# Another order of the steps in the periods without tiles, a lag of 47 tiles instead of 48, and a group's eight dispatch stores in one run on GpSimd

**Profile.** The page is one execution under the profiler, slowest core; times in us unless marked ns, Lnnn a source line. Parts: engine busy times, 40 slices in busy tenths (PEclk is TensorE's granted clock), DMA queues, the critical chain, the costliest instruction groups (busy, mean ns, idle before and its releaser), DMA issues.

```text
span 807.0 us, 24010 instructions
## 1 busy us (share of the span) xinstructions
PE 718.1 (89%) x5035; PEld 564.6 (70%) x5068; DVE 587.5 (73%) x2843; ACT 591.2 (73%) x1426; POOL 537.0 (67%) x553
## 2 busy tenths in 40 slices
PE   5787799999999999999999999999999989499930
PEld 5777777777777777777777777777777656366620
DVE  6788888887878787878787878787887634056636
ACT  3566588888888888888888888888888646267720
POOL 2044557777777777777777777777777777566730
PEclk9999999999999999999999999999999979699965
DMA  8612233333333333333333333333322222499958
GB/s 293 221 51 84 75 102 96 101 106 101 103 104 85 96 101 102 102 102 105 102 105 102 105 105 102 105 102 106 93 79 80 77 80 80 159 295 319 307 178 353
DMA packets 77890, 104.10 MB, mean 129 GB/s; under 512 B 15760, under 2 KB 52624, under 8 KB 77440
## 3 DMA queue, kind: packets, MB, share of 16 engines
q1 hardware_dynamic: 56208, 59.06, 26.4%
q0 software_dynamic: 17008, 35.90, 12.3%
q10 hardware_dynamic: 4608, 8.39, 2.7%
HBM read 57.97 MB, written 45.32 MB: 128 GB/s over the span
## 4 chain that ended last, share of the span: by engine, by line
PE 64%; issue 8%; DMA 7%; POOL 6%; DVE 6%; SPq 1%; DVEq 1%; ACT 0%; POOLq 0%
PE bH L597 23%; PE bO L608 12%; PE bE L501 11%; PE bXH L589 6%; PE bXH L585 4%; POOL expert_rows L469 3%; PE bR L529 3%; POOL dispatched L455 2%; PE bE L513 2%; DMA xg<-dispatched 2%; DMA dispatched<-hx,slot 2%; DMA al_h2T<-expert_rows 1%; PE bT L489 1%; PE bE L521 1%; DMA sel_lk<-expert_rows 1%
## 5 line engine op out<-in xcount | busy, mean ns | idle before, releaser
L469 POOL DMA_INDIRECT expert_rows<-yo,xg x271 | 277.3, 1023 | 101.7 <-issue 76.9
L455 POOL DMA_INDIRECT dispatched<-hx,slot x256 | 252.9, 988 | 136.5 <-issue 80.3
L597 PE MATMUL bH<-w,xh 128*128 x542 | 282.5, 603 | 3.6 <-issue 1.3
L608 PEld LDWEIGHTS bO<-w3s,xh 128*128 128x128 f32 x1084 | 163.1, 193 | 139.0 <-issue 137.6
L1036 DVE TENSOR_TENSOR hid<-sl,bH 128x256 f32<-128x256 f32 x271 | 112.2, 415 | 125.9 <-ACT sl L712 116.4
L608 PE MATMUL bO<-w3s,xh 128*128 x1084 | 168.8, 279 | 2.6 <-ACT yo L716 1.5
L708 ACT ACTIVATE xh<-bXH 128x384 f32<-128x384 f32 (+1 forms) x274 | 132.0, 482 | 40.8 <-PE bXH L589 31.5
L712 ACT ACTIVATE sl<-bH 128x256 f32<-128x256 f32 x271 | 103.6, 382 | 70.9 <-PE bH L597 66.3
L501 PE MATMUL bE<-sc,hT 128*128 128x128 f32 x1024 | 140.0, 281 | 1.3 <-ACT sc L636 1.0
L501 PEld LDWEIGHTS bE<-sc,hT 128*128 128x128 f32 x1024 | 127.7, 196 | 3.7 <-ACT sc L636 2.4
L716 ACT ACTIVATE yo<-bO,xg 128x128 f32<-128x128 f32 x271 | 99.6, 367 | 23.3 <-PE bO L608 9.6
(11 more groups left out here) (117 smaller groups left out, 867.0 us busy)
## 6 DMA issues: line engine op xcount, KB each, us to landing
xg<-dispatched SPq DMA_DIRECT2D x271, 65.0 KB
xall<-in_x SPq DMA_DIRECT2D x32, 256.0 KB
adji<-in_adj_t SPq DMA_DIRECT2D x32, 256.0 KB
sc<-expert_rows SPq DMA_DIRECT2D x16, 512.0 KB
out_x<-xall ACTq DMA_DIRECT2D x32, 256.0 KB
expert_rows<-yo,xg POOLq DMA_INDIRECT x271
w<-in_w SPq DMA_DIRECT2D x1, 4096.0 KB, 15.0
dispatched<-hx,slot POOLq DMA_INDIRECT x256
```

Source lines behind the costliest of these rows:

```text
L455: nc.gpsimd.indirect_dma_start(out=xs[:, :], out_offset=bass.IndirectOffsetOnAxis(ap=slot[b][:, n:n + 1], axis=0), in_=hx[b][:, n * ROW:(n ...
L469: nc.gpsimd.indirect_dma_start(out=y[:, :], out_offset=bass.IndirectOffsetOnAxis(ap=xg[o % RING][:, D:D + 1].bitcast(U32), axis=0), in_=yo ...
L597: nc.tensor.matmul(bH[h_ % 2][:, :], xh[h_ % 2][:, 0:P], w12[:, bass.ds(e * (2 * HID), 2 * HID)], start=True, stop=True).then_inc(s_hp, 1)
L608: last = nc.tensor.matmul(bO[:, 0:D], xh[(c - 1) % 2][:, (1 + h) * P:(2 + h) * P], w3s[:, bass.ds(e * (2 * D) + h * D, D)], start=(h == 0) ...
```

**Old kernel.**

| what | before |
|---|---|
| median of 3 runs | 812.22 us (809.46 to 814.4) |
| the profiled execution, time and span | 808.74 us, 807.0 us |
| busy of the span: TensorE, VectorE, ScalarE, GpSimd | 89%, 73%, 73%, 67% |
| mean granted clock of TensorE | 0.958 of full speed |
| GpSimd: `expert_rows` stores, `dispatched` stores | 271 of 1023 ns, 256 of 988 ns |
| chain that ended last: TensorE, idle issue, DMA, GpSimd, VectorE | 64%, 8%, 7%, 6%, 6% |

**Task.**

```python
n = layernorm(x)                                       # per row
e_k = leaky((n * a_k) @ n.T)          k = 0..3         # per graph, 128x128
alpha = sigmoid(where(adj == k + 1, e_k, -big))
x = x + alpha @ n + bias
h = layernorm(x)
logits = h @ gate_w + gate_b                           # 16 experts
p, idx = top_k(softmax(logits), 2);  p = p / sum(p)
out = x + sum over c in 0, 1 of p[c] * ((silu(h @ w1[idx[c]]) * (h @ w2[idx[c]])) @ w3[idx[c]])
```

**Modification.** The lag is 47 tiles, so that the first tile comes in the last slot of the sixth period and only five periods use `FIRST_ORDER`, which is now written out by itself. A group's D0 to D3 stand together, two periods behind the group, where D2 and D3 stood one period later than D0 and D1; the pads' store and the append of a group's tiles to the list also move one period forward. Groups 0 and 1 append nothing, and group 2's append covers all three. In the first groups OUT and T2 write to banks that the tiles don't use yet. The weights are loaded in four parts, one in each of the first four LOAD steps.

```diff
-LAG = 6
+TLAG = 47
+ALONE = TLAG // TPG
+OWN_OUT, OWN_T2 = 5, 4
+WPARTS = 4
+NO_LIST = 2
...
-        ORDER = [("F", 0), ("T1", 0), ("LISTB", 3), ("X1", 1), ("MIX", ALL), ("NY", 1), ("LOG", 2), ("EVA", 0), ("D2", 3),
-                 ("F", 1), ("LOAD", 0), ("E0", 0), ("EVB", 0), ("NB", 1), ("MIX", 8), ("D3", 3), ("PADS", 3),
-                 ("F", 2), ("E1", 0), ("EVC", 0), ("LG", 2), ("RA", 2), ("CP0", 0), ("MIX", ALL), ("HX", 2),
-                 ("F", 3), ("E2", 0), ("CP1", 0), ("MIX", ALL), ("H2A", 1),
-                 ("F", 4), ("E3", 0), ("PREF", 2), ("CP2", 0), ("MIX", ALL), ("GT", 2), ("H2B", 1), ("ADJ", -1),
-                 ("F", 5), ("CP3", 0), ("SLOT", 2), ("MIX", ALL), ("H1A", -1),
-                 ("F", 6), ("T2", 1), ("LIST", 2), ("MIX", ALL), ("MASK", -1), ("TANH", 0), ("D0", 2),
-                 ("F", 7), ("OUT", 0), ("LROW", 2), ("NX", -2), ("MIX", ALL), ("H2T", 1), ("H1B", -1), ("D1", 2)]
-
-        FIRST_ORDER = [step for step in ORDER if step[0] != "F"]
-        for at in range(len(FIRST_ORDER) - 1, -1, -1):
-            if FIRST_ORDER[at][0] in ("T1", "E0", "E1", "E2", "E3", "T2", "LROW"):
-                FIRST_ORDER.insert(at, ("WARM", 10))
+        ORDER = [("F", 0), ("T1", 0), ("LOG", 2), ("EARLY", 3), ("X1", 1), ("MIX", 14), ("NY", 1), ("LOAD", 0), ("EVA", 0),
+                 ("F", 1), ("LG", 2), ("EV1", 0), ("EV2", 0), ("E0", 0), ("NB", 1), ("MIX", 4),
+                 ("F", 2), ("E1", 0), ("EV3", 0), ("RA", 2), ("HX", 2), ("CP0", 0), ("MIX", ALL),
+                 ("F", 3), ("CP1", 0), ("E2", 0), ("H2A", 1),
+                 ("F", 4), ("E3", 0), ("PREF", 2), ("CP2", 0), ("GT", 2), ("H2B", 1), ("MIX", ALL), ("ADJ", -1),
+                 ("F", 5), ("CP3", 0), ("SLOT", 2), ("MIX", ALL), ("H1A", -1), ("D0", 2), ("D1", 2), ("D2", 2), ("D3", 2),
+                 ("F", 6), ("LIST", 2), ("MIX", 4), ("T2", 1), ("PADS", 2), ("MIX", 8), ("TANH", 0),
+                 ("F", 7), ("H2T", 1), ("OUT", 0), ("LROW", 2), ("NX", -2), ("H1B", -1), ("MASK", -1), ("LISTB", 2),
+                 ("MIX", 8)]
+
+        FIRST_ORDER = [("EVA", 0), ("WARM", 10), ("T1", 0), ("LOAD", 0), ("EARLY", 3), ("X1", 1), ("MIX", ALL), ("LOG", 2),
+                       ("NY", 1), ("LG", 2), ("EV1", 0), ("EV2", 0), ("NB", 1), ("E0", 0), ("MIX", 8), ("E1", 0), ("CP0", 0),
+                       ("EV3", 0), ("HX", 2), ("MIX", 2), ("CP1", 0), ("ADJ", -1), ("E2", 0), ("MIX", ALL), ("MIX", ALL),
+                       ("H2A", 1), ("RA", 2), ("E3", 0), ("PREF", 2), ("GT", 2), ("CP2", 0), ("MIX", ALL), ("CP3", 0),
+                       ("SLOT", 2), ("H2B", 1), ("MIX", 6), ("LIST", 2), ("H1A", -1), ("D0", 2), ("D1", 2), ("D2", 2), ("D3", 2),
+                       ("TANH", 0), ("T2", 1), ("MIX", 8), ("PADS", 2), ("MASK", -1), ("H2T", 1), ("WARM", 10), ("OUT", 0),
+                       ("H1B", -1), ("NX", -2), ("MIX", ALL), ("LROW", 2), ("LISTB", 2)]
...
-            sp.dma_start(w12[:, :], w12d).then_inc(s_w, 16)
-            sp.dma_start(w3s[:, :], w3d).then_inc(s_w, 16)
+
+            def load_weights(i):
+                for size, into, of in ((2 * HID, w12, w12d), (2 * D, w3s, w3d)):
+                    lo, hi = i * (E // WPARTS) * size, (i + 1) * (E // WPARTS) * size
+                    sp.dma_start(into[:, lo:hi], of[:, lo:hi]).then_inc(s_w, 16)
...
-                if step == "LROW":
+                if step == "LROW" and not alone(s, u, NO_LIST):
...
+                    if alone(s, u, NO_LIST):
+                        dve.sem_inc(s_li, LI)
+                        dve.sem_inc(s_list, 1)
+                    else:
+                        chains.append(append(u, b, isinstance(s, int) and u == GROUPS - 1))
```

More of the change, by code:

```diff
@@ L242, in build @@
-        FIRST_ORDER = [step for step in ORDER if step[0] != "F"]
-        for at in range(len(FIRST_ORDER) - 1, -1, -1):
-            if FIRST_ORDER[at][0] in ("T1", "E0", "E1", "E2", "E3", "T2", "LROW"):
-                FIRST_ORDER.insert(at, ("WARM", 10))
-        LAST_S = (TILES - 1 + DEPTH + TPG * LAG) // (2 * TPG)
-        def walk(fn, s, first, last):
+        ORDER = [("F", 0), ("T1", 0), ("LOG", 2), ("EARLY", 3), ("X1", 1), ("MIX", 14), ("NY", 1), ("LOAD", 0), ("EVA", 0),
[7 more added lines that the diff above has]
+                 ("MIX", 8)]
@@ L250, in walk @@
+        AT_START = ("ADJ", "MASK", "H1A", "H1B", "NX", "WARM", "MIX", "F")
+        LAST_S = (TILES - 1 + DEPTH + TLAG) // (2 * TPG)
+        def walk(fn, s, first, last, done):
             for b in range(2):
-                for step, back in (FIRST_ORDER if last < LAG // 2 else ORDER):
+                for step, back in (FIRST_ORDER if 2 * last + b < ALONE else ORDER):
                     if step == "F":
-                        c = TPG * (b - LAG) + back
+                        c = TPG * b + back - TLAG
@@ L261, in walk @@
                     lo, hi = 2 * first + at, 2 * last + at
+                    if first == last:
+                        if (step, lo) in done:
+                            continue
+                        done.add((step, lo))
                     if hi >= 0 and lo < GROUPS:
@@ L267, in program, with entries, alone @@
         def program(eng, fn):
+            done = set()
+            for step, back in FIRST_ORDER:
+                if back == -1 and step not in AT_START:
+                    done.add((step, 0))
+                    fn(step, 0, 0, None)
             for s in range(LOOP[0]):
-                walk(fn, s, s, s)
+                walk(fn, s, s, s, done)
             with eng.Fori(LOOP[0], LOOP[1]) as s:
-                walk(fn, s, LOOP[0], LOOP[1] - 1)
+                walk(fn, s, LOOP[0], LOOP[1] - 1, None)
+            done = set()
             for s in range(LOOP[1], LAST_S + 1):
-                walk(fn, s, s, s)
+                walk(fn, s, s, s, done)
+        def entries(s, u):
+            if isinstance(s, int) and u in (NO_LIST, GROUPS - 1):
+                return TPG * (NO_LIST + 1) if u == NO_LIST else LAST
+            return NEW
+        def alone(s, u, own):
+            return isinstance(s, int) and u < own
         def has(s, c):
@@ L369, in body @@
                         load_x(u + 3, 1 - b)
+                    if isinstance(s, int) and u < WPARTS:
+                        load_weights(u)
                 if step == "F" and has(s, c):
-                    if (c + TPG * LAG) % TPG == 0:
-                        if not (isinstance(s, int) and u - 3 > GROUPS):
-                            wait(sp, s_list, u - 3)
+                    if c % TPG == 0:
+                        k = c // TPG
+                        if not (isinstance(s, int) and 2 * s + k + 3 > GROUPS):
+                            wait(sp, s_list, 2 * s + k + 3)
                             apart(sp)
-                            wait(sp, s_d0[b], (s - 1) * (GB * 16))
+                            wait(sp, s_d0[k % 2], (s + k // 2 + 2) * (GB * 16))
                             apart(sp)
-                            wait(sp, s_d1[b], (s - 1) * (GB * 16))
-                        if isinstance(s, int) and u == GROUPS + 3:
+                            wait(sp, s_d1[k % 2], (s + k // 2 + 2) * (GB * 16))
+                        if isinstance(s, int) and 2 * s + k == 0:
+                            sp.wait_ge(s_d0[1], GB * 16)
+                            sp.wait_ge(s_d1[1], GB * 16)
+                        if isinstance(s, int) and 2 * s + k + 3 == GROUPS:
                             sp.wait_ge(s_pads, 16)
@@ L480, in _, with selected @@
             pe.wait_ge(s_small, 16 * 7)
+            def selected(s, u, n):
+                return min(KINDS * u + n, KINDS * GROUPS) if isinstance(s, int) else KINDS * u + n
             def body(step, s, b, c):
@@ L494, in body @@
                     wait(pe, s_sc, u * KINDS + k + 1)
[L495 to L498, removed]
+                    if k == 0 and not alone(s, u - 1, OWN_OUT):
+                        wait(pe, s_x1, u - 1 + 1)
+                    if k == 1 and not alone(s, u - 2, OWN_T2):
+                        wait(pe, s_h2T, u - 2 + 1)
                     wait(pe, s_sel, u * KINDS + k - 1)
@@ L508, in body @@
                         pe.wait_ge(s_bias, 8)
-                    wait(pe, s_sel, u * KINDS + KINDS - 1)
-                    nc.tensor.matmul(bE[:, 0, :], ones[:, :], bias3[:, :], start=True, stop=False, skip_group_check=True)
+                    into = bO[:, :] if alone(s, u, OWN_OUT) else bE[:, 0, :]
+                    if alone(s, u, OWN_OUT):
+                        wait(pe, s_x1, u)
+                    else:
+                        wait(pe, s_sel, selected(s, u, 3))
+                    nc.tensor.matmul(into, ones[:, :], bias3[:, :], start=True, stop=False, skip_group_check=True)
                     wait(pe, s_al, u + 1)
                     for g in range(GB):
-                        last = nc.tensor.matmul(bE[:, 0, g * D:(g + 1) * D], al[:, g * P:(g + 1) * P], hN[b][:, g * D:(g + 1) * D],
```

(46 more changed lines are left out.)

**Outcome.** The kernel now needs 1.3% less time.

The kernel after takes 798.8 us (797.47 to 804.7, 4 runs) against 811.35 us; the ratio is 0.9865 with a 95% interval of 0.9821 to 0.9909. In a later set, nine runs of the same kernel gave 802.74 us against 809.86 us, ratio 0.9903 (0.9863 to 0.9942). The profiled execution took 800.01 us, span 798.2 us.

The account below looks back on a forecast made before the run. The prediction took GpSimd's scatters to bound the middle stage (periods of at least 20.3 us) and VectorE's work, 13.6 us, the periods before the first tile. Sum: 812.2 - 7 - 3 - 2.5 = about 800 us, range 789 to 811.

Parts of the forecast that it names:

- The middle stage keeps its pace: Between 100 and 640 us: GpSimd is full with 78 scatters in 100 us, so a period can't be shorter than 20.3 us.
- Shorter periods without tiles: Five periods before the first tile: fewer warming matmuls, no lists for groups 0 and 1; 1.4 us each, 7 us.
- The weights in four parts: At the start: spreading the 6 MB of weights over four periods may help the first ones a little; no size given.
- Four more dispatch stores ahead of the first tile: Before the first tile, where GpSimd has idle time: at most 5 us less in its full stage, 3 us taken.
- 2 to 3 us less of TensorE's wait for tile 232: At the end: the pads' store comes two tile stores earlier, shortening TensorE's 10.6 us wait by about 2 to 3 us.
- The run of eight dispatch stores costs nothing: In periods with tiles: the run holds GpSimd for 10.2 us, four tiles' time, which eight output buffers cover.
- The way to the other side, TensorE's clock: Five periods without tiles: less warming lowers the clock, score products take twice as long, 19 us, total 819 us; slower: 0.09.

**Why the time fell, and what of the prediction held.**

The main cause: GpSimd's single stream of scatters sets the time from about 110 us on to the pads' store, and the change starts it earlier, makes it wait less at its start and puts two tile stores behind the pads' store (the one store at the end of the dispatching, for which the last tiles wait). That store comes at 683.8 us instead of 691.66, 7.9 us earlier, and the span ends 8.8 us earlier. That GpSimd has no slack was shown directly: one memset more per group, which widened the gap between two scatters by 0.83 us, made the kernel 23.1 us slower, and 28 x 0.83 is 23.2 us.

The forecast was 800 us. The measured times are 798.8 us in one set and 802.74 in another, with the kernel before at 811.35 and 809.86: 12.5 and 7.1 us less. The total held, in part by luck: of its three terms (7 us of shorter periods, 3 us of earlier dispatch stores, 2.5 us at the pads' store) one did not exist, another took effect otherwise than said, and the profiled executions are 8.8 us apart and not the 12.5 of the sum.

- *The middle stage keeps its pace, bound by GpSimd at 1.27 us a scatter.* Right: 78 scatters in 100 us before and after. From tile 24's to tile 200's store eight tiles take 20.79 us before and 20.90 after, 2.4 us lost over that stretch. GpSimd's stores of 1.3 us and more instead of 0.97, about one a period, are a little costlier there (over the 352 scatters between those two stores the time beyond 1.27 us each is 12.9 us against 10.4); what makes them long stays open.
- *Shorter periods without tiles, 7 us: fewer warming matmuls and no lists for the first two groups, with VectorE's work as the floor.* The mechanism is right and the size is near: the five take 70.7 us instead of 76.4, and they start 1.7 us earlier, 7.4 us in all at group 5. The sum took 16.4 us for each of the five, which only the last two had; the first three had 13.3 to 15.2 us. Both named parts count. Putting back ten warming matmuls ahead of seven steps, and nothing else, gave a ratio to the kernel before of 0.9967, against 0.9865 and 0.9903 for the change, which is 5 to 8 us; with the old way of ordering put back as well it was 0.9929, 2 to 5 us. Keeping the lists of groups 0 and 1, which is work of VectorE, cost 3.0 us, with group 5 reached 4.4 us later. Which of the two counts more the noise doesn't let one say. The weights in four parts, from which a little was hoped, show no effect: with the old way of ordering and the weights still in parts the first group was no earlier than before (24.23 us against 24.33).
- *Four more dispatch stores ahead of the first tile, 3 us.* This step failed. In both kernels 32 dispatch stores stand ahead of the first tile's store (111.5 us before, 101.4 after), because before D2 and D3 of the fourth group still slipped in before it. The term that exists in its place is the one slot less of lag: the first tile's store leads by 10.1 us where group 5 leads by 7.4. But by tile 24 the lead was 7.9 us, and by tile 200 5.5 us.
- *2 to 3 us less of TensorE's wait for tile 232.* The two stores, 2.5 us, are there in GpSimd's stream. The wait is not shorter (10.32 us against 10.59), since TensorE is held back by the same stream and runs out of tiles earlier too, at 681.1 us instead of 689.0; the gain shows as an earlier wait. With the dispatch stores and the pads' store at their old places the kernel was 4.2 us slower, of which three tile stores ahead of the pads' store can be 3.8 us (three and not two, since the lag of 47 puts one more there). So the 2.5 us of this term were the right size for two stores; what was wrong is where they would show.
- *The run of eight dispatch stores costs nothing.* Right as far as measured: spread over three slots the kernel took 804.49 us, ratio 0.9935 to the kernel before, no faster than with the run (0.9865 and 0.9903), and from tile 24's store to tile 200's it took 459.3 us against 459.9 and 461.5.
- *The way to the other side, TensorE's clock: 19 us for the score products at the lower level.* It exists, and was priced far too high. The granted clock from 20 to 100 us was 0.94 before and 0.87 in the profiled execution of the change, where the attention products of three groups took 2.07 us instead of 1.16, 2.7 us in all, and the periods were shorter even so. With ten warming matmuls put back ahead of seven steps they took 1.16 us again, at a clock of 0.94, but the time was 805.42 us: the warming cost more than the clock gave back. The clock also fell where the tiles start. With the dispatch stores spread, the tiles' first products ran at the lower level (2.07 us for a pair that took 1.12), and the period in which the tiles start took 22.3 us instead of 18.5; in three more of the edited kernels the clock from 90 to 100 us was 0.52 to 0.68 and that period took 22.0 us or more, and in one at 0.64 it took 19.0 us. Over the thirteen executions of the changed kernel the seven with a mean granted clock of 0.956 or more took 797.5 to 802.0 us, and the six below it 802.7 to 806.1. For the kernel before, with 0.960 on average, this tie is much weaker (correlation of time and clock -0.1 to -0.4, against -0.8). So some 5 us go with the lower clock in about half of the executions. That this is why the two sets differ (three of four executions at 0.956 or more in one, four of nine in the other) is likely and not shown; their intervals overlap in any case.

The single undoings (4.2 us for the place of the stores, 3.0 us for the lists, 5 to 8 us for the warming) come to more than the 7.1 us of the second set. They don't add; each may also move where the clock falls, which wasn't separated, and each is known to about 3 us.

**What to carry to other kernels.**

Where an engine issues one thing after another at a fixed cadence, multiply count by cadence before believing a busy share: GpSimd was busy for 67% of the span and 77% of the stage that mattered, and yet full there, as 0.30 us between two scatters isn't counted: 78 x 1.27 us is 99 us of 100. What helped here was starting the stream earlier and putting the store that others wait for ahead of two that nobody waits for. And an instruction added on purpose, timed by its cadence, tells in one run whether an engine has slack.

**What the runs showed of the hardware.**

- One more slot of lag made VectorE stop for 4.9 to 5.6 us eight times, once in each turn of the hardware loop but one, with 41 packets on the instruction queue q14 between 200 and 560 us where the other kernels had 2 to 4, and the kernel took 37 us more in all. Its loop has the same steps; only the period in which the tiles start and the tile that falls on each slot changed. What decides it wasn't found.
- In the periods without tiles, from 20 to 100 us, TensorE was busy for 59.3 us of 80 after the change, and its granted clock was 0.87 and 0.91 in the two profiled executions; with ten warming matmuls ahead of seven steps it was busy for 64.9 us and the clock 0.94. Over whole executions of the one changed program the mean clock went from 0.947 to 0.961, and the time from 806.1 to 797.5 us.
- An indirect store from GpSimd mostly kept its 0.97 + 0.30 us (about one in sixteen took 1.3 us or more instead of 0.97), whether the one before it went to the same buffer or to the other, in a run or alternating.
